# A GNN message stage: the PSUM flush moved ahead in VectorE's instruction order

## The chip, the cores and the metric

One core of a Trainium2 chip. The metric is the device time of one execution in microseconds; three executions were timed, and one more view comes from a profiled execution (its trace gives the start and length of every instruction on each engine). PE is TensorE, DVE is VectorE, ACT is ScalarE, POOL is GpSimd, SP is SyncE.

## The reference

The layer takes node features x [1250, 512], 40,000 edges sorted by destination, and three branches:

```python
xn = layernorm(x)
x = x + gnn(xn, src, dst, edge_attr_20, edge_weight, edge_attr_3, ...) + linear_attention(xn)
x = x + mixture_of_experts(layernorm(x))
```

The part that matters here is the gnn's edge work. For each edge, 8 blocks of 128 message values are built from the gathered row of the source node (a scalar block s and a vector of three, v), from the edge's direction Y and from four filter blocks W computed earlier, and summed over the edges of each destination node:

```python
s2 = stack([sj * Y0, (vj . Yv) / sqrt(3)])      # scalar messages
v2 = stack([sj * Yv, vj * Y0])                  # vector messages
x_ij = concat([s2 * W[:2], v2 * W[2:4]])
agg = segment_sum(x_ij, dst, n)                 # [1250, 8 * 128]
```

Two further groups of message blocks in the reference are never read by what follows, and the kernel does not build them.

## The kernel before, in words

The kernel writes one stream of instructions for each engine by hand; engines meet only at semaphores, and each engine takes its instructions in the order written. Nothing is reordered by a planner. The program runs in stages: node tables and attention, edge filters (until about 510 us), the message stage (TensorE works on it from about 544 to 1128 us), node mixing, experts.

**The message stage.** The edges, padded for each of 10 blocks of 125 nodes, lie in 322 tiles of 128 edges. Tiles are cut into 52 runs; a run holds edges of one node block and has 16, 8, 4, 2 or 1 tiles. The tiles are worked through in 81 groups (q = 0 to 80) of 4 tiles (group 60 has 2), in an order written by `run_order`: a run of 16 tiles (four groups), then a group made of short runs (2 + 1 + 1 tiles, later 2 + 2), then a run of 8 (two groups), then one of 4 (one group). So a stretch of eight groups repeats. Runs end with these groups: 3, then three short runs with 4, then 6, 7, and so on every eight groups up to 39. From group 40 on the short group holds only two runs (groups 44 and 52), then one (group 60). After that runs end with groups 59, 60, 62, 63, 67, 69, 70, 74, 76, 77, 79, 80.

Each group passes through these steps:
- SyncE loads the edge records (`record_slot`, 6 slots), GpSimd gathers the source nodes' rows with indirect DMAs (`GB`, 5 slots).
- VectorE, `scalar_parts(q)` (L1600): multiplies the gathered scalar block by two filter blocks.
- ScalarE, `direction_products(q)` (L1136): 12 instructions per group that scale blocks by the direction, three per tile. They write the message slot (`MB`, 2 slots) and so wait, tile by tile, for `summed` of group q-2.
- VectorE, on group q-1 while it is in iteration q: `dot_first` (L1616) and `dot_second` (L1621) add up the dot product, `message_d` (L1627) multiplies the gathered vectors by their filter, `message_b` (L1635) finishes the last block. Between them `onehot_of(q, t)` (L1610) builds a one-hot matrix for each tile of group q.
- TensorE, `sums(q)`: first one matmul per tile from `GB` (L2147), which waits for `message_d` (semaphore `d_ready`), then one per tile from the message slot (L2152), which waits for `message_b` (`b_ready`). Both accumulate over the tiles of a run in two PSUM banks of the run. There are four such pairs of banks (`PSS` = 4), so the first matmul of run r waits until run r-4 has been flushed:

```python
if n == 0 and r >= PSS:
    pe.wait_ge(flushed, r - PSS + 1)
```

- VectorE, `flush(r, q)` (L1647): adds the pair of banks of a run that has ended to the node block's sums in SBUF. The block's offset is read into a register first (L1641), and the flush waits for `summed` up to group q and for the flush before it.

VectorE's iteration q therefore handles group q (scalar products and one-hots), group q-1 (messages) and group q-3 (flush of the runs that ended with it). Four tiles on TensorE are eight entries in the profile for each of the two lines.

Of the kernel before, what the change touches and what calls it, by code (L numbers as in the profile page):

```python
# [86 lines left out]
def gps_layer(nc, x, src, dst, edge_attr_20, edge_attr_3, edge_weight, W_in2f_s, W_in2f_v, Wf1, bf1, Wf2, bf2,  # L87
# [40 lines left out]
    with ctx:  # L128
# [218 lines left out]
        def message_slot(q):  # L347

            return MB[:, (q + 1) % MBS, 0:tiles_in(q)]
# [92 lines left out]
        def tiles_in(q):  # L442

            return sum(n for _, _, n in SCHEDULE[q])

        def table_entry(run):

            return run[0] * MAXRUNS + run[1]
# [5 lines left out]
        def runs_ending(q):  # L454

            return [RUN.index(run) for run, at, n in SCHEDULE[q] if at + n == SIZES[run[0]]]
# [9 lines left out]
        def tiles(q):  # L466

            return sum(tiles_in(u) for u in range(q))
# [775 lines left out]
        def _(dve):  # L1244
# [349 lines left out]
            def scalar_parts(q):  # L1594

                n = tiles_in(q)
                dve.wait_ge(rec_in[q % RBS], records(q))
                dve.wait_ge(gathered[q % GBS], gathers(q))
                gb = GB[:, q % GBS, 0:n]
                v.tensor_tensor(gb[:, :, 0:2, :].rearrange("p t k n -> p k t n"),  # L1600
                                record_slot(q)[:, :, 0:2 * C].rearrange("p t (k n) -> p k t n", k=2),
                                gb[:, :, 1, :].unsqueeze(1).to_broadcast([P, 2, n, C]), ALU.mult).then_inc(g_ready, 1)

            def onehot_of(q, t):
                if t >= tiles_in(q):
                    return
                if q >= OHS and t == 0:
                    dve.wait_ge(summed, tiles(q - OHS + 1))
                rec = record_slot(q)[:, t, 4 * C:REC]
                v.tensor_scalar(OH[:, q % OHS, t, 0:NT], iota_f[:, 0:NT], rec[:, 3:4], rec[:, 5:6], ALU.is_equal,  # L1610
                                ALU.mult).then_inc(onehot, 1)

            def dot_first(q):
                p = message_slot(q)
                dve.wait_ge(pc_ready, tiles(q + 1))
                v.tensor_tensor(p[:, :, 4, :], p[:, :, 4, :], p[:, :, 5, :], ALU.add).then_inc(dot_sum, 1)  # L1616

            def dot_second(q):
                p = message_slot(q)
                dve.wait_ge(dot_sum, 2 * q + 1)  # L1620
                v.tensor_tensor(p[:, :, 4, :], p[:, :, 4, :], p[:, :, 6, :], ALU.add).then_inc(dot_sum, 1)  # L1621

            def message_d(q):

                n = tiles_in(q)
                vec = GB[:, q % GBS, 0:n, 2:5, :]
                v.tensor_tensor(vec, vec, record_slot(q)[:, :, 2 * C:3 * C].unsqueeze(2).to_broadcast([P, n, 3, C]),  # L1627
                                ALU.mult).then_inc(d_ready, 1)

            def message_b(q):  # L1630
                m = message_slot(q)
                dve.wait_ge(dot_sum, 2 * q + 2)
                if q >= MBS:
                    dve.wait_ge(summed, tiles(q - MBS + 1))
                v.tensor_tensor(m[:, :, 3, :], m[:, :, 4, :], record_slot(q)[:, :, 3 * C:4 * C], ALU.mult)\  # L1635
                    .then_inc(b_ready, 1)

            def flush(r, q):

                c = table_entry(RUN[r])  # L1640
                word = dve.value_load(goff[0:1, c:c + 1], min_val=0, max_val=(NB - 1) * MSG)  # L1641
                dve.wait_ge(summed, tiles(q + 1))
                if r:
                    dve.wait_ge(flushed, r)
                dst_ap = acc[0:NT, ds(word, MSG)]
                b = 2 * (r % PSS)
                v.tensor_tensor(dst_ap, dst_ap, PS[0:NT, b:b + 2, :].rearrange("p b n -> p (b n)"), ALU.add)\  # L1647
                    .then_inc(flushed, 1)
# [30 lines left out]
            for q in range(2, GROUPS + 3):  # L1679
                new, old = q < GROUPS, q <= GROUPS  # L1680
                if new:
                    scalar_parts(q)
                    onehot_of(q, 0)
                if old:
                    dot_first(q - 1)
                if old:
                    dot_second(q - 1)
                if new:
                    onehot_of(q, 1)
                if old:  # L1690
                    message_d(q - 1)
                if new:
                    onehot_of(q, 2)
                if old:
                    message_b(q - 1)
                if new:
                    onehot_of(q, 3)
                if q >= 3:
                    for r in runs_ending(q - 3):
                        flush(r, q - 3)  # L1700


            def activate(t):
# [614 lines left out]
```

## Time and profile before

| | us |
|---|---|
| median of 3 runs | 1332.12 |
| lowest, highest | 1331.06, 1333.28 |
| the profiled execution's own time | 1333.28 |
| its span in the trace | 1331.5 |
| TensorE busy | 1219.0 |
| VectorE busy | 1077.1 |
| mean granted TensorE clock | 0.959 of full speed |

The trace's span is 1.8 us shorter than the time of the same execution; the rest lies around it. Times in the rows are microseconds from the span's start. The length given for a block of matmuls includes a modelled end, so a block listed with 3.60 us is followed by the next one 3.43 us after its start, and a gap on TensorE is listed 0.1 to 0.2 us shorter than start-to-start times make it.

### The profile page before, as it was taken

Reading aid. Unit: us, or ns where it says so; the run is one execution under the profiler, and the core shown is the slowest. Engines: PE = TensorE matmul, PEld = TensorE weight load, DVE = VectorE, ACT = ScalarE, POOL = GpSimd, SP = SyncE. Lnnn points to the kernel's source line nnn. Section 1 sums busy time; section 2 is a strip of 40 time slices with the busy share of each in tenths; the row PEclk is TensorE's granted clock in tenths of the full one; section 3 lists DMA queues with packets and bytes.
Section 4 is the critical chain, followed back from the end, with each engine's and each line's share of the span. In section 5 each row is a group of like instructions: output and inputs, shape, how many; then the busy total and the mean of one; then the engine's idle time right before and its main releaser. Section 6 shows DMA issues by size and latency. Waiting matters only on the chain.

```text
span 1331.5 us, 16153 instructions
## 1 busy us (share of the span) xinstructions
PE 1219.0 (92%) x4175; PEld 712.2 (53%) x4175; DVE 1077.1 (81%) x2018; ACT 824.5 (62%) x1821; POOL 837.1 (63%) x785
## 2 busy tenths in 40 slices
PE   5989999999999999889999999999989999968992
PEld 3566666667777664334444444444434444866870
DVE  5868888899899994689999999999978996577325
ACT  3667777767777660557676667667756774773320
POOL 7167777777777775667777877778675670051215
PEclk9989999999999999889999999999989999968995
DMA  9137775777789866888888888888778871545437
GB/s 271 55 125 291 284 281 209 306 275 282 271 294 346 281 234 267 303 277 277 305 297 286 310 287 299 302 309 296 274 274 278 304 264 36 208 174 166 161 117 235
DMA packets 103664, 336.58 MB, mean 253 GB/s; under 512 B 16261, under 2 KB 17197, under 8 KB 94229
## 3 DMA queue, kind: packets, MB, share of 16 engines
q0 software_dynamic: 56896, 186.92, 39.4%
q1 hardware_dynamic: 46676, 148.63, 32.5%
q8 instruction: 35, 0.57, 0.2%
q14 instruction: 57, 0.46, 0.1%
HBM read 211.34 MB, written 124.14 MB: 252 GB/s over the span
## 4 chain that ended last, share of the span: by engine, by line
PE 73%; DVE 9%; ACT 6%; DMA 5%; issue 4%; POOL 3%; SPq 0%; DVEq 0%; POOLq 0%; ACTq 0%
PE PS L2147 20%; PE PS L2152 18%; PE PS L2083 12%; PE PS L2274 6%; PE PS L1971 3%; PE PS L1961 3%; ACT RR L1136 2%; PE PS L1943 2%; DVE RR L1467 2%; PE PS L2042 2%; DMA X<-in_x 1%; PE PS L2050 1%; DMA RR<-node_table,RR 1%; POOL RR L941 1%; PE PS L2254 1%
## 5 line engine op out<-in xcount | busy, mean ns | idle before, releaser
L1136 ACT ACTIVATE RR<-RR 128x256 f32<-128x256 f32 x966 | 394.3, 494 | 224.1 <-PE PS L2152 180.3
L891 POOL DMA_INDIRECT RR<-node_table,RR x322 | 417.5, 1296 | 168.4 <-ACT RR L1136 71.0
L857 POOL DMA_INDIRECT edge_records<-RR x316 | 320.0, 1013 | 115.2 <-issue 67.2
L2147 PE MATMUL PS<-RR 128*125 128x512 f32 x644 | 297.1, 605 | 21.7 <-DVE RR L1627 9.6
L2152 PE MATMUL PS<-RR 128*125 128x512 f32 x644 | 289.6, 592 | 0.0
L2147 PEld LDWEIGHTS PS<-RR 128*125 128x125 f32 x644 | 121.8, 191 | 186.0 <-issue 174.6
L2152 PEld LDWEIGHTS PS<-RR 128*125 128x125 f32 x644 | 120.9, 188 | 156.1 <-issue 156.1
L1467 DVE TENSOR_TENSOR RR<-PS,RR 128x512 f32<-128x512 f32 x237 | 161.1, 687 | 29.6 <-PE PS L2083 28.0
L2083 PE MATMUL PS<-wf_high,h_high 128*128 128x512 f32 x316 | 146.6, 464 | 1.6 <-ACT RR L1090 1.5
L1627 DVE TENSOR_TENSOR RR<-RR 128x1536 f32<-128x1536 f32 (+1 forms) x81 | 141.0, 1740 | 0.0
L2083 PE MATMUL PS<-wf_high,h_low 128*128 128x512 f32 x316 | 125.1, 396 | 0.0
L2083 PE MATMUL PS<-wf_low,h_high 128*128 128x512 f32 x316 | 124.9, 395 | 0.0
L1600 DVE TENSOR_TENSOR RR<-RR 128x1024 f32<-128x1024 f32 (+1 forms) x81 | 98.4, 1215 | 21.5 <-DMA RR<-node_table,RR 21.4
L1610 DVE TENSOR_SCALAR RR<-iota_f,RR 128x125 f32<-128x125 f32 x322 | 109.9, 343 | 4.3 <-PE PS L2152 4.3
L1616 DVE TENSOR_TENSOR RR<-RR 128x512 f32<-128x512 f32 (+1 forms) x81 | 55.5, 685 | 39.3 <-ACT RR L1136 39.3
L1090 ACT ACTIVATE RR<-PS 128x512 f32<-128x512 f32 x79 | 46.8, 592 | 54.2 <-DVE RR L1440 48.6
L2083 PEld LDWEIGHTS PS<-wf_high,h_high 128*128 128x128 f32 x316 | 60.2, 191 | 26.1 <-issue 15.4
L1647 DVE TENSOR_TENSOR RR<-RR,PS 125x1024 f32 x52 | 63.2, 1215 | 9.1 <-PE PS L2152 6.5
L2083 PEld LDWEIGHTS PS<-wf_low,h_high 128*128 128x128 f32 x316 | 60.1, 190 | 17.3 <-issue 9.1
L2083 PEld LDWEIGHTS PS<-wf_high,h_low 128*128 128x128 f32 x316 | 59.6, 189 | 14.2
L1450 DVE SCALAR_TENSOR_TENSOR RR<-PS,RR 128x512 f32<-128x512 f32 x79 | 54.0, 683 | 6.8 <-ACT RR L1075 6.8
L2050 PE MATMUL PS<-fT,wf_parts 128*128 128x512 f32 x79 | 43.9, 556 | 16.9 <-ACT fT L1062 16.9
(340 smaller groups left out, 1841.8 us busy)
## 6 DMA issues: line engine op xcount, KB each, us to landing
RR<-edge_records SPq DMA_DIRECT2D x73, 1040.0 KB, 6.5
expert_inputs<-RR SPq DMA_DIRECT2D x8, 2560.0 KB, 14.4
RR<-in_L_ffn_beta_w SPq DMA_DIRECT2D x8, 1024.0 KB, 6.7
expert_w_raw<-in_L_ffn_expert_w SPq DMA_DIRECT2D x8, 1024.0 KB, 7.7
expert_outputs<-RR SPq DMA_DIRECT2D x27, 256.0 KB, 2.0
RR<-edge_records SPq DMA_DIRECT2D x10, 520.0 KB, 5.0
edge_records<-RR POOLq DMA_INDIRECT x322, 3.8
RR<-node_table,RR POOLq DMA_INDIRECT x322, 5.1
```

The costliest lines, as they stand in the source:

```text
L857: g.indirect_dma_start(out=rec_dram, out_offset=place, in_=ST[:, j, :], in_offset=None).then_inc(scattered[c], 16)
L891: g.indirect_dma_start(out=GB[:, q % GBS, t, 1:5, :].rearrange("p k n -> p (k n)"), out_offset=None, in_=tab_dram, in_offset=bass.Indirect ...
L1136: last = a.activation(message_slot(q)[:, t, k:k + 5:4, :], GB[:, q % GBS, t, 0:k + 3:k + 2, :], ACT.Copy, scale=record_slot(q)[:, t, 4 * C ...
L1467: v.tensor_tensor(ST[:, c * STEP + j, 0:4 * C], PS[:, w_bank(m, j), :], b2_rows, ALU.add)\
L1600: v.tensor_tensor(gb[:, :, 0:2, :].rearrange("p t k n -> p k t n"), record_slot(q)[:, :, 0:2 * C].rearrange("p t (k n) -> p k t n", k=2), ...
L1610: v.tensor_scalar(OH[:, q % OHS, t, 0:NT], iota_f[:, 0:NT], rec[:, 3:4], rec[:, 5:6], ALU.is_equal, ALU.mult).then_inc(onehot, 1)
L1627: v.tensor_tensor(vec, vec, record_slot(q)[:, :, 2 * C:3 * C].unsqueeze(2).to_broadcast([P, n, 3, C]), ALU.mult).then_inc(d_ready, 1)
L1647: v.tensor_tensor(dst_ap, dst_ap, PS[0:NT, b:b + 2, :].rearrange("p b n -> p (b n)"), ALU.add)\
L2083: last = te.matmul(PS[:, w_bank(m, j), :], part[:, c % 2, edges], weights[:, :, :].rearrange("p k n -> p (k n)"), start=(j > 0 and weights ...
L2147: te.matmul(PS[0:NT, 2 * (r % PSS), :], OH[:, q % OHS, t, 0:NT], GB[:, q % GBS, t, 1:5, :].rearrange("p k n -> p (k n)"), start=(n == 0), ...
L2152: te.matmul(PS[0:NT, 2 * (r % PSS) + 1, :], OH[:, q % OHS, t, 0:NT], message_slot(q)[:, t, 0:4, :].rearrange("p k n -> p (k n)"), start=(n ...
L2274: last = te.matmul(PS[:, 2 + n % 2, :], x[:, n % 2, k, :], w[:, k, :], start=(j == 0), stop=(j == len(terms) - 1))
```

## The change

In VectorE's loop of the message stage the flush of the runs that ended with group q-3 is issued between `dot_first(q - 1)` and `dot_second(q - 1)`, where it was the last step of the iteration. Nothing else is different; the functions themselves are untouched.

```diff
                 if old:
                     dot_first(q - 1)
+                if q >= 3:
+                    for r in runs_ending(q - 3):
+                        flush(r, q - 3)
                 if old:
                     dot_second(q - 1)
                 if new:
...
                     message_b(q - 1)
                 if new:
                     onehot_of(q, 3)
-                if q >= 3:
-                    for r in runs_ending(q - 3):
-                        flush(r, q - 3)
```

## Rows read from the trace of the kernel before

**Rows 1.** The page, busy time of each engine and share of the span.
```profile
PE 1219.0 (92%) x4175; PEld 712.2 (53%) x4175; DVE 1077.1 (81%) x2018; ACT 824.5 (62%) x1821; POOL 837.1 (63%) x785
```
**Rows 2.** Busy time by stretch of the message stage; columns in the header.
```profile
core 0: us, PE busy (x) PEld busy (x) DVE busy (x) ACT busy (x) POOL busy (x), PEclk, DMA share, GB/s
644.78:701.88 57.10, 55.41 (x129) 23.90 (x129) 53.29 (x79) 39.18 (x97) 43.63 (x33) 1.00 0.85 296
830.42:886.17 55.75, 55.17 (x129) 23.91 (x129) 52.06 (x78) 39.39 (x98) 43.38 (x32) 1.00 0.86 301
1004.65:1121.38 116.73, 116.73 (x273) 51.06 (x272) 104.01 (x155) 80.97 (x199) 67.59 (x56) 1.00 0.69 235
```
**Rows 3.** TensorE in order of time: start, length, line, idle before and releaser.
```profile
804.30 3.60 PE L2152 MATMUL PS<-RR 128*125 128x512 f32 x8
811.16 3.60 PE L2152 MATMUL PS<-RR 128*125 128x512 f32 x8
816.08 3.67 PE L2147 MATMUL PS<-RR 128*125 128x512 f32 x8 [1.32 <-DVE RR L1647]
823.02 3.60 PE L2147 MATMUL PS<-RR 128*125 128x512 f32 x8
830.42 3.67 PE L2147 MATMUL PS<-RR 128*125 128x512 f32 x8 [0.38 <-issue]
...
1121.38 3.60 PE L2147 MATMUL PS<-RR 128*125 128x512 f32 x8
```
**Rows 4.** VectorE in order of time, iterations 38 to 41.
```profile
810.35 0.69 DVE L1616 TENSOR_TENSOR RR<-RR 128x512 f32<-128x512 f32 x1 [0.79 <-ACT RR L1136]
811.07 0.69 DVE L1621 TENSOR_TENSOR RR<-RR 128x512 f32<-128x512 f32 x1
811.68 0.34 DVE L1610 TENSOR_SCALAR RR<-iota_f,RR 128x125 f32<-128x125 f32 x1
811.94 1.75 DVE L1627 TENSOR_TENSOR RR<-RR 128x1536 f32<-128x1536 f32 x1
...
814.72 1.21 DVE L1647 TENSOR_TENSOR RR<-RR,PS 125x1024 f32 x1
815.85 1.22 DVE L1600 TENSOR_TENSOR RR<-RR 128x1024 f32<-128x1024 f32 x1
...
817.24 0.68 DVE L1616 TENSOR_TENSOR RR<-RR 128x512 f32<-128x512 f32 x1
...
821.60 1.21 DVE L1647 TENSOR_TENSOR RR<-RR,PS 125x1024 f32 x1
823.03 1.22 DVE L1647 TENSOR_TENSOR RR<-RR,PS 125x1024 f32 x1 [0.21 <-DVE RR L1647]
824.46 1.22 DVE L1647 TENSOR_TENSOR RR<-RR,PS 125x1024 f32 x1 [0.21 <-DVE RR L1647]
...
826.99 0.68 DVE L1616 TENSOR_TENSOR RR<-RR 128x512 f32<-128x512 f32 x1
...
828.57 1.75 DVE L1627 TENSOR_TENSOR RR<-RR 128x1536 f32<-128x1536 f32 x1
...
832.75 0.68 DVE L1616 TENSOR_TENSOR RR<-RR 128x512 f32<-128x512 f32 x1
```
**Rows 5.** ScalarE in order of time, the products of group 38.
```profile
812.28 4.89 ACT L1136 ACTIVATE RR<-RR 128x256 f32<-128x256 f32 x12 [1.97 <-PE PS L2152]
```
**Rows 6.** VectorE, then TensorE, in order of time, group 69.
```profile
1041.60 0.69 DVE L1616 TENSOR_TENSOR RR<-RR 128x512 f32<-128x512 f32 x1 [1.02 <-ACT RR L1136]
1043.19 1.75 DVE L1627 TENSOR_TENSOR RR<-RR 128x1536 f32<-128x1536 f32 x1
1045.85 3.60 PE L2147 MATMUL PS<-RR 128*125 128x512 f32 x8
```
**Rows 7.** Lines L1641, L1647, 809 to 815.5 us: ns min/median/max, first and last start.
```profile
L1641 DVEq TENSOR_LOAD <-run_sums x1: 314/314/314, 811.8 to 811.8; - x1
L1647 DVEq FUSED_REGOPS  x1: 57/57/57, 812.5 to 812.5; - x1
```
**Rows 8.** TensorE in order of time and one stretch's granted clock (PEclk).
```profile
982.37 5.37 PE L2147 MATMUL PS<-RR 128*125 128x512 f32 x8 [2.46 <-issue]
994.66 6.72 PE L2147 MATMUL PS<-RR 128*125 128x512 f32 x8 [3.48 <-DVE RR L1627]
982.37:987.74 5.37, 5.37 (x9) 2.31 (x10) 3.54 (x6) 0.00 (x0) 4.44 (x4) 0.68 0.77 258
```

## The prediction

> **What bounds the kernel now.** I read the page first. TensorE is busy 92% of the span, VectorE 81%, ScalarE 62% [rows 1]. An average says little here, so I read busy time by stretch: in the message stage (about 544 to 1128 us), the only stage that the diff touches, TensorE is busy 55.41 of 57.10 us in one stretch of eight groups, 55.17 of 55.75 in a later one, and all of the last 17 groups, while VectorE is busy 53.29, 52.06 and 104.01 us of the same stretches [rows 2]. So TensorE sets the pace and VectorE runs 1 to 4 us per stretch below it.
>
> TensorE's order of time shows the pitch [rows 3] (groups counted back from the last, 80, whose L2147 block starts at 1121.38): the two L2152 blocks of groups 35 and 36 start at 804.30 and 811.16, 6.87 us for a group, 3.43 for each half: first the gathered half (L2147, "D" below, needs message_d), then the product half (L2152, "B", needs message_b). Eight groups without a wait are 54.93 us, so a stretch of 57.10 holds 2.17 us of waiting and one of 55.75 holds 0.82. D of group 37 could start at 811.16 + 3.43 = 814.59 but starts at 816.08: 1.49 us. D of group 39 could start at 823.02 + 6.87 = 829.89 but starts at 830.42: 0.53.
>
> VectorE's order of time tells the causes [rows 4]. The first: group 37 opens a run whose pair of banks is released by the flush of the run that ended with group 35, and this flush runs at 814.72 to 815.93, last in its iteration. The second: three flushes from 821.60 to 825.68 (the three short runs of group 36) push iteration 40 back, and message_d of group 39 ends at 828.57 + 1.75 = 830.32, 0.10 before TensorE starts.
>
> Then the loop that feeds message_d. ScalarE starts group 38's direction products at 812.28, 1.12 after B of group 36 started, and dot_first(38) follows at 817.24, another 4.96 later [rows 3, 4, 5]. So dot_first(q-1) starts no sooner than 6.08 us after B of group q-3. From dot_first(37) at 810.35 to the end of message_d(37) at 813.69 is 3.34 us; with 0.10 for the signal TensorE could have had it at 813.79. It wanted it at 814.59. **Message_d has 0.80 us of slack in front of TensorE.** The tail of the stage gives the same: dot_first(69) waits for ScalarE until 1041.60, its message_d ends at 1044.94, and D of group 69 starts at 1045.85 with no gap [rows 6].
>
> **The change, part by part.** It adds no instruction and removes none: 52 flushes, each with its register load, move from behind onehot(q,3) to between dot_first(q-1) and dot_second(q-1).
>
> What it takes away. The flush that releases group 37's banks would start near 811.2 and end near 812.4, before 814.59: the wait of 1.49 goes. The iteration after a triple still starts after the same amount of VectorE work, so the 0.53 is not simply removed; it is worked out again below.
>
> What it adds: each flush now lies ahead of message_d(q-1). Price of one, called s. A flush holds the next instruction back by 815.85 - 814.72 = 1.13 us [rows 4]. It cannot start at once: its register load begins at 811.8, just after the semaphore of dot_second (over at 811.76) let the sequencer go on, and the flush's last register step is at 812.5, over at 812.57; some 0.8 us of sequencer work that other instructions hide today [rows 7]. Behind a dot_first that has itself waited for ScalarE nothing is queued to hide it, so the flush starts about 0.85 after dot_first instead of the 0.60 of an instruction that is ready (as 811.68 after 811.07). Today dot_second starts 0.72 after dot_first. So s = 0.85 + 1.13 - 0.72 = 1.26. Lower bound: load fully hidden, 0.60 + 1.13 - 0.72 = 1.01. Upper bound: a pitch of 1.43, as between chained flushes, in place of 1.13: 1.56. Where VectorE was not waiting the sequencer runs ahead and I take 1.05. A second and third flush add 1.43 each (821.60, 823.03, 824.46). The Trainium skill (DMA: Bandwidth & Descriptors, Latency and other measured facts) puts a floor of about 600 ns under such a register load; the row here has 0.31 us. By the page a single flush would start about 0.3 later, s near 1.5 and the total some 6 us higher; I go by the row.
>
> An iteration without a flush is 5.76 us of VectorE work (dot_first at 826.99 and 832.75, no wait between) [rows 4]. Now one stretch of eight groups, moved to the new order, from the same start:
> - Iteration 38 (one flush): dot_first 810.35, message_d ends 813.69 + 1.26 = 814.95, D(37) starts 815.05 and not 814.59: stall 0.46. B(37) 818.48, D(38) wanted 821.91.
> - Iteration 39 (three flushes): dot_first(38) at 810.35 + 5.76 + 1.26 = 817.37 (ScalarE allows 817.24). Message_d ends 3.34 + 1.05 + 2 x 1.43 = 7.25 later, 824.62; D(38) 824.72: stall 2.81.
> - Iteration 40 (none): dot_first(39) 827.04, message_d 830.38, D(39) wanted 831.59: no stall; the 0.53 is gone too.
> - Iteration 41 (one): dot_first(40) is held by ScalarE until B(38) 828.15 + 6.08 = 834.23: stall 0.46. Iteration 42 (one): the stall before it gives room, none. Three iterations without a flush: none.
>
> Sum 3.73 against 2.17: +1.56 us, in the five stretches with a triple (short runs in groups 4, 12, 20, 28, 36): +7.8. The two stretches with a double (groups 44, 52) have 0.46 + 1.38 + 0.46 = 2.30 against 0.82: +3.0. In the tail, groups 61 and 62 already wait for message_d (D starts at 982.37 and 994.66 behind gaps of 2.46 and 3.48 [rows 8]), and iterations 62 and 63 hold one flush each: +1.26 twice. Five further lone or first-of-pair flushes (iterations 65, 70, 72, 77, 79) at 0.46: 2.3. Tail: +4.8. Together +15.6 us; with s at 1.01 the same walk gives +10.9, at 1.56 +25.5. The last iterations flush in the same order as today: nothing.
>
> What is queued behind the moved flush: dot_second, three one-hot builds, message_d, message_b and the next scalar products. The one-hot builds are for group q, needed two TensorE groups later; message_b(37) ends at about 815.9, B wants it at 818.48; both stay covered. The flush's own wait (B of group q-3 complete) is always over, since dot_first needs ScalarE work that itself starts only when these matmuls are under way. SyncE's record loads and GpSimd's gathers wait for work of groups five and six back and gain time with a slower TensorE.
>
> **TensorE's clock.** Gaps of 1.32 us (before 816.08) left it at 2.4 GHz; the eight matmuls took 3.67. After the gap of 2.46 before 982.37 the same eight took 5.37 against the usual 3.60, at a granted clock of 0.68, and after 3.48 they took 6.72 [rows 3, 8]. The new stall of 2.81 would be listed as about 2.65 idle, just above the 2.46. Bounds: no fall in any triple stretch, 0; a fall in all five, 5 x 1.77 = 8.9. I take four, since 2.65 lies nearer to the gap that cost speed than to the one that didn't but barely past it: +7.1. Double stalls (1.4) are like the gaps that cost nothing.
>
> Sum: 15.6 + 7.1 = 22.7 us. Against the profiled execution's own 1333.28 that is 1356.0; it lies 1.16 above the median of the runs, so the median should be 1332.12 + 22.7 = 1354.8, say 1355.
>
> **The rivals.**
> - *The early release wins.* If message_d could absorb the flushes, all 2.17 of five stretches and 0.82 of two would go: -12.5 us, 1319.6. For it: the 1.49 wait for a flush is real and does vanish. Against it: 0.80 us of slack and 1.26 of flush. It decides only where a flush costs message_d less than about 1 us: three of them less the 0.80 must stay below today's 2.17. The Trainium skill (PSUM - Partial Sum Buffer, Summary: rules for kernel authors) says "Evacuate promptly", which taken alone speaks for this. Chance 0.06.
> - *No net change.* The stalls only change place, 1332, if message_d's lateness is hidden by TensorE running later anyway, as in iteration 40. Chance 0.05.
> - *Stalls without a clock fall.* +10.9 to +17: 1343 to 1349. For it: 2.65 is close to the bound. Chance 0.22.
> - *Forecast.* Stalls and several falls, 1350 to 1362. Chance 0.52.
> - *More.* s near 1.56 and five falls, 25.5 + 8.9 = 34.4, 1366; the already cold groups 61 and 62 may also stay cold longer. Chance 0.15.
>
> The range 1342 to 1365 leaves out both rivals of the other sign and part of the last. This kernel's runs tell 0.2% (2.7 us) from no change; faster by more 0.06, within 0.05, slower 0.89.
>
> **What the changed profile would show.** No wait of L2147 for L1647. Flush right behind L1616, L1621 about 1.9 us after L1616 in iterations with one flush and 4.6 to 4.8 with three. L2147 idle for L1627: about 0.3 listed at lone flushes, 2.65 at five places, 1.2 at two. Stretches of eight groups at 58.7 us (60.4 where the clock fell) and 57.2. A lower granted clock right after the long stalls. The forecast is wrong if message_d has more slack than 0.80, if ScalarE can start earlier than I think once TensorE waits, or if gaps of 2.65 leave the clock alone.

## The result: 1354.7 us, 1.7% slower

| | before | changed |
|---|---|---|
| median, us | 1331.59 (4 runs) | 1354.70 (4 runs) |
| lowest to highest | 1327.55 to 1333.28 | 1350.85 to 1355.99 |
| profiled execution, us | 1333.28 | 1353.98 |
| its span | 1331.5 | 1352.2 |

The ratio is 1.0168, with a 95% interval of 1.0147 to 1.0188: +23.1 us between the medians, where 22.7 had been forecast. The two profiled executions, which the traces below show, lie 20.7 us apart. The kernel before was run again beside every experiment, and its median over such pools moved between 1328 and 1332; each ratio below is against its own pool, and "+n us" with a ratio is worked out from the ratio.

The page of the changed kernel, busy time, answers to [rows 1]. No engine has notably more work; the span is longer, and TensorE's share fell from 92% to 90%.
```profile
PE 1222.9 (90%) x4175; PEld 709.1 (52%) x4175; DVE 1077.6 (80%) x2018; ACT 824.4 (61%) x1821; POOL 846.0 (63%) x785
```
TensorE by stretches of eight groups, from the gathered half ("D", L2147) of group 5 to that of group 13, and so on to group 53; columns as in [rows 2].
```profile
586.17:644.94 58.77, 55.69 (x129) 23.67 (x129) 53.19 (x79) 38.93 (x96) 41.96 (x32) 1.00 0.80 280
644.94:705.51 60.57, 57.38 (x128) 24.29 (x129) 53.36 (x79) 39.18 (x97) 43.36 (x33) 0.97 0.82 281
705.51:765.05 59.54, 55.93 (x129) 23.60 (x129) 53.10 (x79) 39.48 (x98) 43.10 (x33) 1.00 0.83 283
765.05:825.52 60.47, 57.38 (x129) 24.24 (x129) 53.28 (x79) 38.91 (x96) 41.98 (x32) 0.97 0.81 281
825.52:886.07 60.55, 57.38 (x128) 24.25 (x129) 53.37 (x79) 39.16 (x97) 43.34 (x33) 0.97 0.81 276
886.07:943.51 57.44, 55.68 (x128) 23.73 (x129) 52.10 (x78) 39.19 (x97) 41.54 (x33) 1.00 0.86 299
```
VectorE is busy as long as before (53.1 to 53.4 us against 53.29, and 52.10 against 52.06 in the last). A stretch that took 57.10 us takes 58.77 in the first line, where the granted clock is 1.00 throughout, and 60.5 where it is 0.97. The third, also at 1.00, takes 59.54; there VectorE waited for late gathers too (2.12 and 0.79 us).

TensorE in order of time, groups 37 to 40 ("D" of a group is its L2147 block, "B" its L2152 block), answers to [rows 3].
```profile
825.52 3.67 PE L2147 MATMUL PS<-RR 128*125 128x512 f32 x8 [0.27 <-issue]
829.02 3.60 PE L2152 MATMUL PS<-RR 128*125 128x512 f32 x8
835.28 5.37 PE L2147 MATMUL PS<-RR 128*125 128x512 f32 x8 [2.66 <-DVE RR L1627]
840.49 3.60 PE L2152 MATMUL PS<-RR 128*125 128x512 f32 x8
843.92 3.60 PE L2147 MATMUL PS<-RR 128*125 128x512 f32 x8
...
851.20 3.67 PE L2147 MATMUL PS<-RR 128*125 128x512 f32 x8 [0.25 <-issue]
```
The wait for a flush (1.32 listed in [rows 3]) is gone. Group 37 now waits a little for message_d (0.27), group 38 waits 2.66 for L1627 and then runs its eight matmuls in 5.37 us instead of 3.67, group 39 doesn't wait, and the last line (0.25) is group 40.

VectorE in order of time: iteration 39 with three flushes, and iteration 41 with one, whose dot_first waited for ScalarE. It answers to [rows 4].
```profile
827.84 0.68 DVE L1616 TENSOR_TENSOR RR<-RR 128x512 f32<-128x512 f32 x1
828.53 1.22 DVE L1647 TENSOR_TENSOR RR<-RR,PS 125x1024 f32 x1
829.96 1.22 DVE L1647 TENSOR_TENSOR RR<-RR,PS 125x1024 f32 x1 [0.21 <-DVE RR L1647]
831.39 1.22 DVE L1647 TENSOR_TENSOR RR<-RR,PS 125x1024 f32 x1 [0.21 <-DVE RR L1647]
832.53 0.68 DVE L1621 TENSOR_TENSOR RR<-RR 128x512 f32<-128x512 f32 x1
833.13 0.34 DVE L1610 TENSOR_SCALAR RR<-iota_f,RR 128x125 f32<-128x125 f32 x1
833.39 1.75 DVE L1627 TENSOR_TENSOR RR<-RR 128x1536 f32<-128x1536 f32 x1
...
846.53 0.69 DVE L1616 TENSOR_TENSOR RR<-RR 128x512 f32<-128x512 f32 x1 [2.06 <-ACT RR L1136]
847.35 1.22 DVE L1647 TENSOR_TENSOR RR<-RR,PS 125x1024 f32 x1
848.49 0.68 DVE L1621 TENSOR_TENSOR RR<-RR 128x512 f32<-128x512 f32 x1
```
Message_d(38) ends at 833.39 + 1.75 = 835.14, and TensorE starts at 835.28. With three flushes dot_second comes 4.69 us after dot_first, with one 1.96, where it was 0.72.

The register load of that lone flush (line L1641, 846 to 849 us), as in [rows 7]: it starts only when dot_first has been let go, and 0.8 us later the flush runs (847.35).
```profile
L1641 DVEq TENSOR_LOAD <-run_sums x1: 301/301/301, 846.5 to 846.5; - x1
```

### The profile page after: what moved, and what is told of

Same layout as the page of the kernel before. It is cut to its first block, busy times and chain, and to the rows that moved or that the text cites. A ratio compares the mean times of both kernels' runs of the same rounds, so it can differ in the third digit from the quotient of the medians.

```text
span 1352.2 us, 16153 instructions
## 1 busy us (share of the span) xinstructions
PE 1222.9 (90%) x4175; PEld 709.1 (52%) x4175; DVE 1077.6 (80%) x2018; ACT 824.4 (61%) x1821; POOL 846.0 (63%) x785
## 4 chain that ended last, share of the span: by engine, by line
PE 63%; DVE 15%; ACT 7%; issue 6%; DMA 5%; POOL 3%; DVEq 1%; SPq 0%; POOLq 0%; ACTq 0%
PE PS L2147 16%; PE PS L2152 13%; PE PS L2083 11%; PE PS L2274 6%; ACT RR L1136 4%; PE PS L1971 3%; PE PS L1961 3%; DVE RR L1627 3%; PE PS L1943 2%; DVE RR L1467 2%; PE PS L2042 2%; DMA RR<-node_table,RR 2%; DVE RR L1647 1%; POOL RR L941 1%; DMA X<-in_x 1%
## 5 line engine op out<-in xcount | busy, mean ns | idle before, releaser
L891 POOL DMA_INDIRECT RR<-node_table,RR x322 | 426.0, 1323 | 182.5 <-ACT RR L1136 81.3
L2147 PE MATMUL PS<-RR 128*125 128x512 f32 x644 | 302.6, 614 | 36.8 <-DVE RR L1627 27.9
L2152 PE MATMUL PS<-RR 128*125 128x512 f32 x644 | 289.6, 592 | 0.0
L2147 PEld LDWEIGHTS PS<-RR 128*125 128x125 f32 x644 | 121.3, 193 | 209.9 <-issue 203.8
L2152 PEld LDWEIGHTS PS<-RR 128*125 128x125 f32 x644 | 120.9, 188 | 155.7 <-issue 155.7
L1627 DVE TENSOR_TENSOR RR<-RR 128x1536 f32<-128x1536 f32 (+1 forms) x81 | 140.9, 1740 | 0.0
L1647 DVE TENSOR_TENSOR RR<-RR,PS 125x1024 f32 x52 | 63.5, 1221 | 12.9 <-PE PS L2152 6.9
L1083 ACT ACTIVATE h_high<-RR 128x512 fp32r<-128x512 f32 x79 | 49.1, 622 | 16.8 <-PE PS L2083 16.8
```

Of the source, the lines that this page charges most:

```text
L891: g.indirect_dma_start(out=GB[:, q % GBS, t, 1:5, :].rearrange("p k n -> p (k n)"), out_offset=None, in_=tab_dram, in_offset=bass.Indirect ...
L2147: te.matmul(PS[0:NT, 2 * (r % PSS), :], OH[:, q % OHS, t, 0:NT], GB[:, q % GBS, t, 1:5, :].rearrange("p k n -> p (k n)"), start=(n == 0), ...
L2152: te.matmul(PS[0:NT, 2 * (r % PSS) + 1, :], OH[:, q % OHS, t, 0:NT], message_slot(q)[:, t, 0:4, :].rearrange("p k n -> p (k n)"), start=(n ...
```

## The experiments

All are variants of VectorE's loop of the message stage; TensorE's program is the same in each. A "lone" flush is the only one of its iteration. In experiments 1, 2 and 5 to 9 the added lines shift line numbers: the flush may be L1649, the gathered half is L2150 there.

**1. Lone flushes moved, several in one iteration left last.**
```diff
                 if old:
                     dot_first(q - 1)
+                if q >= 3 and len(runs_ending(q - 3)) == 1:
+                    for r in runs_ending(q - 3):
+                        flush(r, q - 3)
...
-                if q >= 3:
+                if q >= 3 and len(runs_ending(q - 3)) > 1:
                     for r in runs_ending(q - 3):
                         flush(r, q - 3)
```


> Single flushes stay in the changed place, the iterations with two or three flushes keep them last, as before. Theory (the changed kernel loses mostly because three flushes stand ahead of message_d): the 2.81 us stall of group 38's kind goes, but the flushes still fill VectorE, so group 39's kind waits about 1.8 us; a stretch with a triple has 0.46 + 1.77 + 0.46 = 2.7 us of stalls against 2.17 before, a double one 1.3 against 0.8, the tail +4.8: about +8 us against the kernel before (1340), no gap listed over 1.7 in the regular stretches and so no fall of TensorE's clock there. Rival (every moved flush costs alike, 52 x 0.4 us): 1347 or more.

Measured: 1343.26 us median, ratio 1.0098 (1.0066 to 1.0130). TensorE, groups 37, 39 and 41 of this kernel:
```profile
815.28 3.67 PE L2150 MATMUL PS<-RR 128*125 128x512 f32 x8 [0.27 <-issue]
830.78 3.67 PE L2150 MATMUL PS<-RR 128*125 128x512 f32 x8 [1.53 <-issue]
845.04 3.67 PE L2150 MATMUL PS<-RR 128*125 128x512 f32 x8 [0.30 <-DVE RR L1627]
```
The waits are where the theory put them. D of group 39 comes 15.50 us after that of group 37, 1.77 more than two groups take (1.53 listed), as expected, and the clock is kept in these stretches. The rival, that every moved flush costs alike, doesn't fit: only two of the three lone flushes of a stretch are followed by a wait of TensorE. The time, +13 us with an interval from +9 to +17, lies above the +8 expected and below the rival's; the profiled execution (1340.76) is 7.5 above that of the kernel before, and what the other runs add isn't explained.

**2. The register load ahead of dot_first.**
```diff
+                words = [block_of(r) for r in runs_ending(q - 3)] if q >= 3 else []
                 if old:
                     dot_first(q - 1)
                 if q >= 3:
-                    for r in runs_ending(q - 3):
-                        flush(r, q - 3)
+                    for r, word in zip(runs_ending(q - 3), words):
+                        flush(r, q - 3, word)
```
`block_of` holds the first two lines that `flush` had.

> The changed order, with each flush's register load issued ahead of dot_first's wait. Theory (0.25 us of a lone flush's 1.26 is a register load that nothing hides): dot_second comes 1.73 us after dot_first and not 1.96, lone flushes stall TensorE 0.2 and not 0.46; together about 5 us less than the changed kernel: 1349 with the same number of clock falls, 1343 with none. Rival (the sequencer's work was never exposed, the extra 0.2 lies in the PSUM read): no difference to the changed kernel, 1354.

Measured: 1347.84 us, ratio 1.0132 (1.0097 to 1.0167), about 5 us under the changed kernel; but the intervals overlap, and its profile has one clock fall against three and two, so the time alone would not settle it. VectorE, a lone flush behind a dot_first that has waited for ScalarE:
```profile
843.15 0.69 DVE L1616 TENSOR_TENSOR RR<-RR 128x512 f32<-128x512 f32 x1 [1.45 <-ACT RR L1136]
843.76 1.21 DVE L1649 TENSOR_TENSOR RR<-RR,PS 125x1024 f32 x1
844.89 0.68 DVE L1621 TENSOR_TENSOR RR<-RR 128x512 f32<-128x512 f32 x1
```
The flush now comes 0.61 us after dot_first and not 0.82, and dot_second 1.74 after it and not 1.96 (1.73 had been expected). The 0.2 us was the sequencer's load, not the read of PSUM.

**3. All flushes ahead of dot_first**, behind onehot(q, 0).
```diff
                     onehot_of(q, 0)
+                if q >= 3:
+                    for r in runs_ending(q - 3):
+                        flush(r, q - 3)
                 if old:
                     dot_first(q - 1)
-                if q >= 3:
-                    for r in runs_ending(q - 3):
-                        flush(r, q - 3)
```


> All flushes between onehot(q,0) and dot_first(q-1), where VectorE otherwise waits up to 1.0 us for ScalarE. Theory (lone flushes are then hidden by that wait, triples are not): lone flushes stall nothing, a triple stalls about 2.3 us, a double 0.9; so +1 to +2 us of stalls against before, and up to 1.7 us more for each of five gaps of some 2.2 us if TensorE's clock falls there: 1332 to 1340. Rival (any flush ahead of message_d costs its 1.13 us less 0.8): 1345.

Measured: 1334.51 us, ratio 1.0022 (1.0000 to 1.0044). TensorE behind three of the five triples; two have the same gap of 1.98 and different clocks:
```profile
707.21 5.37 PE L2147 MATMUL PS<-RR 128*125 128x512 f32 x8 [1.98 <-DVE RR L1627]
766.58 5.13 PE L2147 MATMUL PS<-RR 128*125 128x512 f32 x8 [2.50 <-DVE RR L1627]
825.19 3.67 PE L2147 MATMUL PS<-RR 128*125 128x512 f32 x8 [1.98 <-DVE RR L1627]
```
In these stretches no lone flush stalls TensorE: they fit into VectorE's wait for ScalarE. The triples still do, and a stretch loses as much as in the kernel before (707.21 - 650.07 = 57.14 us from one such block to the next, against 57.10).

**4. All flushes behind message_d.**
```diff
                 if old:
                     message_d(q - 1)
+                if q >= 3:
+                    for r in runs_ending(q - 3):
+                        flush(r, q - 3)
```
(and none behind dot_first).

> All flushes between message_d(q-1) and onehot(q,2). Theory (VectorE's backlog of flushes around a triple costs about 2.1 us however they are placed before the next message_d; the wait for the released banks is only a part of that): the release wait falls from 1.49 to about 0.4, message_b is late by 0.2, and group 39's kind waits 1.5 and not 0.53; the sum stays at 2.1 of 2.17, so 1330 to 1333, no clock fall. Rival (the 1.49 release wait is a loss of its own and is won here, as message_d is not delayed): 5 x 1.1 us, 1326 or less.

Measured: 1329.41 us, ratio 1.0003 (0.9978 to 1.0027): no difference. TensorE, groups 37 and 39:
```profile
815.56 3.67 PE L2147 MATMUL PS<-RR 128*125 128x512 f32 x8 [0.20 <-DVE RR L1647]
...
831.04 3.67 PE L2147 MATMUL PS<-RR 128*125 128x512 f32 x8 [1.26 <-issue]
```
The release wait falls from 1.32 to 0.20 listed, and what is won there comes back two groups later, where 0.38 became 1.26. **The 1.49 us of the kernel before was not a loss of its own.** From dot_first(37) VectorE has two iterations, four flushes and the next message_d to do before D of group 39: 2 x 5.76 + 1.13 + (1.13 + 2 x 1.43) + 3.34 = 19.98 us. TensorE, if never stopped, would want it 828.32 - 810.35 = 17.97 us after dot_first(37). Some 2.1 us (with 0.10 for the signal) are lost to this backlog, however they are shared out among waits.

**5 to 8. At most one flush in an iteration**, in each of the four places. The loop keeps a list:
```diff
+            pending = []
             for q in range(2, GROUPS + 3):
                 new, old = q < GROUPS, q <= GROUPS
+                pending += [(r, q - 3) for r in (runs_ending(q - 3) if q >= 3 else [])]
+                due = pending[:1] if q < GROUPS + 2 else list(pending)
+                del pending[:len(due)]
...
-                if q >= 3:
-                    for r in runs_ending(q - 3):
-                        flush(r, q - 3)
+                for r, ended in due:
+                    flush(r, ended)
```
5, last in the iteration:

> Flushes last in the iteration, as before, but at most one in an iteration; the others wait their turn in the next ones. Theory (a release wait of 1.49 us plus a backlog wait of about 0.6 make the 2.17): the backlog waits go, the release wait stays in five stretches: 1.5 us of stalls in a triple stretch, none in a double one, tail unchanged: 5 us less than before, about 1326. Rival (only the number of flushes counts): no difference.

6, between dot_first and dot_second, the place of the change:

> The changed place (between dot_first and dot_second), at most one flush in an iteration. Theory (it is the three in a row ahead of message_d that cost 2.8 us and bring the clock falls): about 0.5 us of stalls per stretch of eight groups, the tail 4.8 us longer, no clock fall outside groups 61 and 62: 4 us less than before, about 1327, that is 27 us less than the changed kernel. Rival (the place alone is at fault, each flush ahead of message_d costs the same): still 1345 or more.

7, ahead of dot_first:

> One flush at most in an iteration, between onehot(q,0) and dot_first(q-1), in VectorE's wait for ScalarE. Theory: banks released in time, no backlog, message_d late by 0.3 us against 0.8 us of slack: no stall of TensorE in the regular stretches: 5 x 2.17 + 2 x 0.82 = 12.5 us less than before, about 1318. Rival (another wait takes the place, such as the gathers' landing once TensorE runs without a pause): 1325 or more.

8, behind message_d:

> One flush at most in an iteration, behind message_d(q-1). Theory: the release wait is 0.4 us in five stretches and nothing else waits: 10 us less than before, about 1321, and some 2 us more than with the flush ahead of dot_first. Rival: as for that kernel, 1325 or more.

Measured:

| one flush at most, placed | median, us | ratio to before (95%) | expected, us |
|---|---|---|---|
| 5, last | 1325.22 | 0.9959 (0.9940 to 0.9978) | 1326 |
| 6, behind dot_first | 1334.03 | 1.0033 (1.0011 to 1.0054) | 1327 |
| 7, ahead of dot_first | 1318.61 | 0.9909 (0.9876 to 0.9943) | 1318 |
| 8, behind message_d | 1323.59 | 0.9952 (0.9930 to 0.9974) | 1321 |

Experiment 5 keeps only the release wait, five times 1.32 listed; the backlog waits are gone. Its profiled execution (1316.59 us) is the fastest of its twelve: there groups 61 and 62 kept the full clock, so it doesn't stand for the median.

Experiment 6 is 18 us faster (1.0033 against 1.0168) than the changed kernel, so the flushes in a row carry most of its loss; but I had expected 7 us more. TensorE in this kernel, the blocks of groups 13, 15, 17 and 18, each behind one flush; groups 14 and 16 have no gap:
```profile
643.70 3.67 PE L2150 MATMUL PS<-RR 128*125 128x512 f32 x8 [0.26 <-issue]
657.93 3.67 PE L2150 MATMUL PS<-RR 128*125 128x512 f32 x8 [0.22 <-issue]
...
672.21 3.67 PE L2150 MATMUL PS<-RR 128*125 128x512 f32 x8 [0.28 <-DVE RR L1627]
679.48 3.67 PE L2150 MATMUL PS<-RR 128*125 128x512 f32 x8 [0.16 <-DVE RR L1627]
```
Every other flush stalls TensorE by about 0.5 us (14.23 and 14.28 us for two groups of 6.87), not only the first of a row. (In this one stretch the last of the six does so too: that flush starts 1.07 us after its dot_first, and the profile shows nothing that it waited for.) The reason: dot_first of one group is released by TensorE two groups back, so a stall gives room to the group that follows and none to the one after that. I had applied this to pairs and forgotten it for six in a row.

Experiment 7 is the fastest of all: 12 us under the kernel before by the ratio, 10.5 between the two medians. VectorE, an iteration of it, and TensorE over the group that opens a run:
```profile
638.69 0.34 DVE L1610 TENSOR_SCALAR RR<-iota_f,RR 128x125 f32<-128x125 f32 x1
638.95 1.22 DVE L1647 TENSOR_TENSOR RR<-RR,PS 125x1024 f32 x1
640.08 0.69 DVE L1616 TENSOR_TENSOR RR<-RR 128x512 f32<-128x512 f32 x1
640.80 0.69 DVE L1621 TENSOR_TENSOR RR<-RR 128x512 f32<-128x512 f32 x1
```
```profile
636.63 3.67 PE L2150 MATMUL PS<-RR 128*125 128x512 f32 x8
640.13 3.60 PE L2155 MATMUL PS<-RR 128*125 128x512 f32 x8
643.57 3.66 PE L2150 MATMUL PS<-RR 128*125 128x512 f32 x8
```
From 636.63 to 802.72, 24 groups, TensorE loses 166.09 - 24 x 6.866 = 1.3 us; the kernel before loses 6.5 in as many.

Experiment 8 gained 6 us and not 10. In its profile the release waits are 0.20, 1.84, 1.03, 0.86 and 1.37 and not 0.2 each. Ahead of the 1.84, VectorE's scalar products had waited for a gather:
```profile
639.64 1.23 DVE L1600 TENSOR_TENSOR RR<-RR 128x1024 f32<-128x1024 f32 x1 [2.65 <-DMA RR<-node_table,RR]
...
644.29 1.21 DVE L1647 TENSOR_TENSOR RR<-RR,PS 125x1024 f32 x1
```
The other three long release waits have such a wait ahead of them too (1.84, 1.68 and 2.18 us), and each of the four is 0.81 or 0.82 us shorter than the gather wait before it: the late gathers make them. In all VectorE waited 12.4 us for gathers here and 15.2 in experiment 4, which flushes at the same place, against 3.9 in the kernel before and 6.3 in experiment 7 (580 to 1125 us of each profile). Why they land later was not tried.

**9. The complement of 1: several flushes in the changed place, lone ones last.** The two conditions of experiment 1 are exchanged.

> The complement of the first experiment: only iterations with two or three flushes have them in the changed place, lone flushes stay last as before. Theory (the changed kernel's loss has two parts, several flushes ahead of message_d and lone ones): the release wait of 1.49 us stays, group 38's kind waits 1.7, group 39's kind nothing: 3.2 us in a triple stretch, 1.9 in a double one, the tail as before: about +7.5 us, 1337 with few clock falls. Rival (the triples alone make the changed kernel's loss): 1345 or more.

Measured: 1338.03 us, ratio 1.0057 (1.0031 to 1.0084), +7.6 us. The two waits of a stretch:
```profile
820.24 3.67 PE L2150 MATMUL PS<-RR 128*125 128x512 f32 x8 [1.32 <-DVE RR L1647]
828.95 3.67 PE L2150 MATMUL PS<-RR 128*125 128x512 f32 x8 [1.61 <-DVE RR L1627]
```
The changed kernel's loss has two parts: +13 and +7.6 measured one at a time, 23 together; the intervals are too wide to tell 23 from their sum. Moving both makes the long stall 2.67, and half of such stalls were followed by a lower clock; none of the 1.53 and 1.61 was.

**10. The changed kernel again, for a second profile.**

> The changed kernel once more, for a second profile. Theory (a stall of 2.7 us lowers TensorE's clock in some executions of a place and not in others): again five gaps listed at 2.6 to 2.7 us, of them one to five followed by a block of eight matmuls of about 5.4 us instead of 3.67, not the same ones as in the first profile. Rival (the fall is tied to the place): the same three. Time 1350 to 1356 either way.

Measured: 1353.89 us, ratio 1.0175 (1.0148 to 1.0201). Behind the triples of groups 12, 20, 28 and 36:
```profile
654.36 3.67 PE L2147 MATMUL PS<-RR 128*125 128x512 f32 x8 [2.67 <-DVE RR L1627]
713.23 5.37 PE L2147 MATMUL PS<-RR 128*125 128x512 f32 x8 [2.67 <-DVE RR L1627]
773.83 3.67 PE L2147 MATMUL PS<-RR 128*125 128x512 f32 x8 [2.69 <-DVE RR L1627]
832.70 5.37 PE L2147 MATMUL PS<-RR 128*125 128x512 f32 x8 [2.66 <-DVE RR L1627]
```
In the first profile the blocks behind groups 12, 28 and 36 were slow, here those behind 20 and 36. The fall is not tied to the place, and equal gaps of 2.67 were followed by either level.

## Why the prediction came out, and which terms did not

The time and the mechanism were right. That the sum came within half a microsecond of the difference between the medians is luck: stalls and clock were off by about 3 and 4 us in opposite directions. The sizes below are those of the profiled executions.

- *Message_d has 0.80 us of slack, and a flush ahead of it costs s = 1.26.* Right: dot_second came 1.96 - 0.72 = 1.24 later behind a dot_first that had waited, and a lone flush stalls TensorE 0.25 to 0.27 listed (0.43). Experiment 2 shows that the register load is the exposed part of it (0.22). For this load the row of the trace (0.31 us, s = 1.26) was the better guide than the floor of about 600 ns in the Trainium skill (DMA: Bandwidth & Descriptors, Latency and other measured facts), from which an estimate made s near 1.5.
- *Three in a row.* 3.97 later where 3.91 was worked out; the stall is 835.28 - 832.45 = 2.83 us where 2.81 was. Double ones listed 1.24, where "1.2" was forecast. A stretch without a clock fall is 58.77 us, forecast 58.7.
- *The release wait goes, and the wait of group 39's kind with it.* Both did, in every stretch of the changed kernel. The reading behind the rival "the early release wins" was wrong in a way that I had not seen either: experiment 4 releases the banks early without delaying message_d of the same iteration, and wins nothing.
- *Stalls of 15.6 us: too small.* From group 5 to group 80 TensorE took 22.70 us more (586.17 to 1142.57 against 587.68 to 1121.38, a difference of 556.40 against 533.70). The clock's share of that is three falls of 1.70 less the 1.68 that groups 61 and 62 ran faster by than before (5.10 and 5.31 against 5.37 and 6.72 in [rows 8]): 3.4. So stalls are about 19.3, where the walk gives 16.6 on this stretch (15.6 and the 1.0 that the shorter release wait of group 5 takes off before it). The +1.26 at each of groups 61 and 62 came as 1.23 (gaps of 3.69 and 4.71 against 2.46 and 3.48). Missed: late gathers in one stretch (0.8 of the 59.54), and several small ones, among them 0.38 at the second of the last pair of flushes, which I had at nothing. Against the 22.70 stand 1.51 won before D of group 5 and 0.5 behind group 80, which leaves the 20.7 between the two spans.
- *The clock, +7.1: too large.* It was four falls of 1.77; there were three and two of 1.70 in the two profiles, and the slow blocks of groups 61 and 62 vary by themselves. This is the term that was mis-sized most: 3.4 in the first profile.
- *One-hots, message_b and the queues behind the flush stay covered.* Right for the first two: the product half never waited (0.0 before L2152 on the page in both kernels). Wrong for the gathers, which were to gain time with a slower TensorE: VectorE waited 10.1 and 9.6 us for them in the two profiles of the changed kernel, against 3.9 before. Most of this didn't reach TensorE (the 0.8 above did).

## What to carry to other kernels

A wait at the end of a chain may be only the visible part of a backlog: add up what the in-order engine has to do until each deadline, and see whether moving work earlier shortens that sum or only shifts it. Here spreading three flushes over three iterations, and putting each into a wait that the engine had anyway, gained 0.9%, while moving all of them ahead of the product that TensorE needed next lost 1.7%. And a value that an engine loads into a register costs nothing only as long as something is queued in front of it.

## What the runs showed of the hardware

- Neither the length of a short gap nor its place settles TensorE's clock behind it; what does was not found. With gaps listed at 2.57 to 2.69 us, five of ten in the two profiles of the changed kernel were followed by the lower level (1.2 GHz), each for 1.70 us of lost time; one of five gaps of 2.67 to 2.76 in experiment 2; and one of the three gaps of 1.97 to 1.98 in experiment 3. Gaps up to 1.84 never were in the message stages of these twelve profiles. Groups 61 and 62 took 5.37 and 6.72 us for their eight matmuls in the kernel before and 3.67 each in experiment 5, behind the same gaps of 2.46 and 3.48: 4.75 us between two profiles, with the gaps alike.
- Behind an instruction that waits for a semaphore, a register load and its arithmetic take 0.8 us before the instruction that uses it can run; with several instructions queued it is hidden fully (in the kernel before the flush of 814.72 starts 0.26 us after the start of the one-hot ahead of it). Behind a dot_first that had not waited, some 0.1 us of it still shows (0.69, 828.53 - 827.84, against 0.60).
- Flushes chained by a semaphore have a pitch of 1.43 us for 1.22 of work; where the next instruction doesn't wait for it, the same flush holds it back by 1.13.
